# Six unread products behind each burst of value products in a decoder layer's cross-attention

## The chip, the cores and the metric

One core of one Trainium2 chip runs the whole kernel. The metric is device time in microseconds (us), the median of several executions; a profiled execution has its own time, and the span is the part of it between the first and the last instruction that the profiler saw.

## The reference

The input is 64 sequences of 64 tokens with 256 features. A pre-norm decoder layer is computed in three parts, each added to its input: self-attention with rotary embedding (16 heads on 4 key heads), cross-attention with a context, and a mixture of experts with a shared expert. Only the cross-attention bears on this change. There batch, channels and length are taken from the tensor as it stands, so the 64 tokens are the channels and the 256 features are the positions:

```python
def _L0_xattn_ref(q, k, v, gamma):        # q, k, v: (64, 64, 256)
    qh = q.reshape(B, 8, 8, 256)          # 8 heads of 8 channels
    kh, vh = k.reshape(...), v.reshape(...)
    qk = einsum('bhdq,bhdl->bhql', qh, kh) / sqrt(8)
    ret = einsum('bhql,bhdl->bhdq', softmax(qk), vh)
    return gamma * ret.reshape(B, 64, 256)

x = x + _L0_xattn_ref(_layernorm(x), ctx, ctx, gamma)
```

Each sequence has 8 heads with a 256 by 256 matrix of scores from products over only 8 channels.

## The kernel before

`build` (line 1956) runs three blocks one after the other: self-attention (`block_a`), cross-attention (`block_b`, line 683) and experts (`block_c`). Each has one instruction stream for each engine, ordered by hand, with semaphores between the engines.

**Tiling of block_b.** The unit is a step: one subtile t, which is four heads of one sequence. 64 sequences with two subtiles each make 128 steps. A pair is two sequences, or four steps; `body` (line 1083 for TensorE) is unrolled over eight steps (UN = 8) and holds two pairs; the first round and the last two are written out and the rounds between run in a loop. The four heads k of a step lie in four groups of 32 partitions. 24 of the 32 rows hold the f16 parts of the 8 channels, and one more row holds the negated row maximum, so that the product of scores comes out with the maximum taken off.

**Passes over the scores.** The scores are made twice. Three steps ahead (AHEAD = 3), `maxima_scores` (line 1018) writes them with queries on the partitions into banks 0 and 1 in turn, and VectorE takes the maximum of each row (`reduce_max`, line 952, instruction on line 956). `transpose_max` (line 1054) brings the eight columns of maxima of a step into bank 2, rows 0 to 3, columns 0 to 255. ScalarE copies those four rows as f16 (`copy_max`, line 898) and its DMA queue inserts them in the stationary tile (`insert_max`, line 904). In the step itself `scores` (line 1033) writes the scores transposed into banks 3 to 5, and ScalarE takes the exponential into `pr` (line 926). One step later `products` (line 1040) multiplies the probabilities in f32 with the values: for each half l of the keys, four products of 32 columns each, one for each head j, go into the four row quarters of bank 6. This is the burst of value products, at k = 1 (l = 0) and at k = 3 (l = 1). In step t they belong to step t - 1. A column of ones beside the values gives the denominators. ScalarE copies the numerators (line 912), TensorE transposes them into bank 7 (line 1060), VectorE divides (line 959), TensorE transposes the result back (line 1068) and VectorE adds it to x (line 971).

**Order on TensorE.** For each k of a step: wait for VectorE (`m_red`, two banks for the maxima) and for ScalarE's exponentials (`e_exp`), at k = 0 also for the inserted maxima (`m_in`) and, every second step, for POOL's conversions (`y_cv`, `k_cv`, lines 1013 and 1014); four score products; at k = 1 the transposes of the maxima; at k = 1 and k = 3 the burst of value products; at k = 2 in odd steps the transposes of the numerators and in every fourth step (t % 4 = 2) those of the output.

**The other engines.** VectorE reduces four banks per step and has, in some steps, statistics (k = 2, t % 4 = 0), a division (k = 3, t odd), the addition of the output (k = 3, t % 4 = 2) and a normalisation (end of t % 4 = 3). ScalarE has four exponentials, one copy of maxima with its DMA, and every second step a copy of numerators. POOL converts the two stationary tiles of the steps to come. SyncE loads the context, stores the normalised y and reads it back stacked, and loads the weights of block_c.

The tile `ident` is the 128 by 128 f32 identity that all the transposes use.

Of the kernel before, what the change touches and what calls it, by code (L numbers as in the profile page):

```python
# [21 lines left out]
F16 = mybir.dt.float16  # L22
# [25 lines left out]
XH, XD, XJ = 8, 8, 4  # L48
# [634 lines left out]
def block_b(nc, X, ident, WCh, WCl, a):  # L683
# [4 lines left out]
    with ExitStack() as ctx:  # L688
# [7 lines left out]
        Q = D  # L696
# [21 lines left out]
        B = [ctx.enter_context(nc.psum_tensor(f"b_bank{n}", [P, 512], F32)) for n in range(8)]  # L718
# [20 lines left out]
        def in_loop(eng, body):  # L739

            body(0, True, 2)
            with eng.Fori(1, ROUNDS - 2) as i:
                body(i, False, 2)
            body(ROUNDS - 2, False, 1)
            body(ROUNDS - 1, False, 0)
# [8 lines left out]
        def max_comes(t, first, last):  # L754

            return not (first and t == 0) and not (last and t - 1 + AHEAD >= UN)
# [247 lines left out]

        @block.tensor
        def _(pe):
            def head_rows(j):
                return slice(32 * j, 32 * j + 32)

            def maxima_bank(i, t, k):  # L1010
                r, g = t // 2 % RING, 4 * (UN * i + t) + k
                if k == 0 and t % 2 == 0:
                    pe.wait_ge(y_cv, 4 * i + t // 2 + 1)
                    pe.wait_ge(k_cv, 4 * i + t // 2 + 1)
                if not (isinstance(g, int) and g < 2):
                    pe.wait_ge(m_red, g - 1)

            def maxima_scores(t, k, q):
                r, h, rows = t // 2 % RING, t % 2, head_rows(k)
                ins = nc.tensor.matmul(B[k % 2][:, q * Q:(q + 1) * Q], yst[rows, r, h, q * P:(q + 1) * P],  # L1020
                                       kst[rows, r, h * Q:(h + 1) * Q], start=True, stop=True)
                if q == 1:
                    ins.then_inc(m_mm, 1)

            def scores_bank(s, t, k):
                g = 4 * s + k
                if k == 0:
                    pe.wait_ge(m_in[t % 4], 4 * (s - t % 4) + 16)
                ago = AGO[t % 2][k]
                if not (isinstance(g, int) and g < ago):  # L1030
                    pe.wait_ge(e_exp, g - ago + 1)

            def scores(t, k, l):
                r, h, rows = t // 2 % RING, t % 2, head_rows(ORDER[k])
                ins = nc.tensor.matmul(B[3 + TURN[t % 2][k]][:, l * Q:(l + 1) * Q], kst[rows, r, h * Q + l * P:h * Q + (l + 1) * P],  # L1035
                                       yst[rows, r, h, :], start=True, stop=True)
                if l == 1:
                    ins.then_inc(e_mm, 1)

            def products(i, t, l):  # L1040
                v, h, par = t // 2 % 2, t % 2, t // 4 % 2
                if l == 0:
                    pe.wait_ge(e_exp, 4 * (UN * i + t) + 4)
                if l == 0 and t % 4 == 0:
                    pe.wait_ge(v_cv, 2 * i + t // 4 + 1)
                if l == 0 and h == 0:
                    pe.wait_ge(pv_ok, 4 * i + t // 2)
                for j in range(XJ):
                    ins = nc.tensor.matmul(B[6][32 * j:32 * j + 32, h * Q:(h + 1) * Q], vst[:, par, l, v, XJ * h + j, :],  # L1049
                                           pr[:, 4 * (t % 2) + j, l * Q:(l + 1) * Q], start=l == 0, stop=l == 1)  # L1050
                if l == 1:
                    ins.then_inc(pv, 1)

            def transpose_max(s, t):
                pe.wait_ge(m_red, 4 * s + 4)
                for q in range(2):
                    ins = nc.tensor.transpose(B[2][0:XJ, q * P:(q + 1) * P], mx[:, t % 4, XJ * q:XJ * q + XJ], ident[:, :])
                ins.then_inc(m_tr, 1)

            def transpose_numerators(b, par):  # L1060
                pe.wait_ge(pv_ok, b + 1)
                for h in range(2):
                    for t in range(2):
                        o = (2 * h + t) * P
                        ins = nc.tensor.transpose(B[7][:, o:o + P], num[:, par, h * Q + t * P:h * Q + (t + 1) * P], ident[:, :])
                ins.then_inc(n_tr, 1)

            def transpose_output(p):
                pe.wait_ge(r_ok, 2 * p + 2)
                for t in range(2):  # L1070
                    ins = nc.tensor.transpose(B[7][:, t * P:(t + 1) * P], ret[:, t].rearrange("p b c -> p (b c)"), ident[:, :])
                ins.then_inc(r_tr, 1)

            for s in range(AHEAD):
                for k in range(XJ):
                    maxima_bank(0, s, k)
                    for q in range(2):
                        maxima_scores(s, k, q)
                if s >= 1:
                    pe.wait_ge(m_row, s)  # L1080
                transpose_max(s, s)

            def body(i, first, left):
                last = left == 0
                for t in range(UN):
                    s = UN * i + t
                    more = not (last and t + AHEAD >= UN)
                    divides = t % 2 == 1 and not (first and t < 3)
                    outputs = t % 4 == 2 and not (first and t < 6)
                    for k in range(XJ):  # L1090
                        if more:
                            maxima_bank(i, t + AHEAD, k)
                        scores_bank(s, t, k)
                        for half in range(2):
                            if more:
                                maxima_scores(t + AHEAD, k, half)
                            scores(t, k, half)
                        if k == 1 and max_comes(t, first, last):
                            pe.wait_ge(m_row, s - 1 + AHEAD)
                            transpose_max(s - 1 + AHEAD, (t - 1 + AHEAD) % UN)  # L1100
                        if k % 2 == 1 and not (first and t == 0):
                            products(i if t else i - 1, (t - 1) % UN, k // 2)
                        if k == 2 and (divides or outputs):
                            if divides:
                                if t % 4 == 1:
                                    pe.wait_ge(r_ok, 4 * i + (t - 3) // 2)
                                elif not first or t > 3:
                                    pe.wait_ge(x_new, 2 * i + (t - 7) // 4 + 1)
                                transpose_numerators(4 * i + (t - 3) // 2, ((t - 3) // 2) % 2)
                            else:  # L1110
                                transpose_output(2 * i + (t - 6) // 4)

            in_loop(pe, body)
            for l in range(2):
                products(ROUNDS - 1, UN - 1, l)
            pe.wait_ge(r_ok, SEQS - 1)
            transpose_numerators(SEQS - 1, 1)
            transpose_output(PAIRS - 1)
# [942 lines left out]
```

## Time and profile before

| what | us |
|---|---|
| median of 3 runs (lowest to highest) | 1739.66 (1735.85 to 1740.77) |
| the profiled execution, its own time | 1737.09 |
| its span | 1735.3 |
| TensorE busy in the span | 1526.3 |
| VectorE, ScalarE, POOL busy | 1159.1, 861.6, 843.0 |
| mean granted clock of TensorE | 0.929 |

The span leaves out under 2 us of the execution. Busy times of the engines overlap. The granted clock is a share of 2.4 GHz.

### The profile page before, as it was taken

To read this page: it belongs to the slowest core of one execution; us is meant where nothing else is said; L and a number is where in the kernel's file an instruction comes from. 1 tells how busy PE (TensorE), PEld (TensorE's weight loads), DVE (VectorE), ACT (ScalarE), POOL (GpSimd) and SP (SyncE) were. 2 spreads that over 40 slices of the span, in tenths; PEclk is the share of its full clock that TensorE was granted. 3 is DMA by queue.
4 is the path that set the end of the run, shared out by engine and by line. 5 is a ranking of instruction groups with operands and counts; after the bars stand their busy time and mean duration, and the time that the engine had idled before them with its cause. 6 is when DMAs were issued, how large, how long until landed. Compare 5 with 4: busy or idle time off the path is not lost. (4 is left out here: it accounts for less than half of the span.)

```text
span 1735.3 us, 38700 instructions
## 1 busy us (share of the span) xinstructions
PE 1526.3 (88%) x12491; PEld 840.6 (48%) x12491; DVE 1159.1 (67%) x2465; ACT 861.6 (50%) x1733; POOL 843.0 (49%) x958
## 2 busy tenths in 40 slices
PE   6999999999899999966898898888897896799998
PEld 3565656565565656551232222223233564566645
DVE  7657475756656475736887878878876985566643
ACT  4434334442525243434677767767775431455532
POOL 1343424241524234246667666767652677244464
PEclk9999999999999999986888978978888999899999
DMA  6000000000000000002333233332310122343278
GB/s 224 1 1 1 1 0 0 0 0 0 0 0 0 0 0 0 1 30 69 91 99 97 73 92 87 89 99 81 87 57 13 48 84 93 113 122 119 78 131 176
DMA packets 57640, 97.93 MB, mean 56 GB/s; under 512 B 7904, under 2 KB 42720, under 8 KB 57536
## 3 DMA queue, kind: packets, MB, share of 16 engines
q1 hardware_dynamic: 41216, 69.10, 13.6%
q0 software_dynamic: 15312, 27.44, 6.2%
q8 instruction: 50, 0.82, 0.2%
q10 hardware_dynamic: 1024, 0.26, 0.1%
q14 instruction: 38, 0.31, 0.1%
HBM read 69.09 MB, written 27.56 MB: 56 GB/s over the span
## 5 line engine op out<-in xcount | busy, mean ns | idle before, releaser
L956 DVE TENSOR_REDUCE b_mx<-b_bank 128x2 f32<-128x512 f32 x512 | 338.5, 689 | 107.1 <-PE b_bank L1020 103.7
L926 ACT ACTIVATE b_pr<-b_bank 128x512 f32<-128x512 f32 x512 | 293.4, 596 | 146.0 <-PE b_bank L1035 139.5
L1020 PE MATMUL b_bank<-b_kst,b_yst 32*128 32x256 f16 x1024 | 194.1, 305 | 84.0 <-POOL b_yst L829 32.3
L233 POOL TENSOR_TENSOR a_at<-a_a,a_at 128x512 f16<-128x512 f32 x128 | 146.2, 1164 | 239.6 <-ACT a_at L321 239.6
L406 DVE TENSOR_TENSOR a_qcs<-a_bank,a_tabq 128x512 f32<-128x512 f32 x256 | 162.7, 682 | 93.7 <-PE a_bank L107 93.6
L1035 PE MATMUL b_bank<-b_yst,b_kst 32*128 32x256 f16 x1024 | 193.3, 303 | 0.0
L1049 PE MATMUL b_bank<-b_pr,b_vst 128*32 128x256 f32 x2048 | 191.3, 451 | 0.9 <-ACT b_num L912 0.5
L1020 PEld LDWEIGHTS b_bank<-b_kst,b_yst 32*128 32x128 f16 x1024 | 55.0, 95 | 261.6 <-DVE b_mx L956 81.9
L105 PE MATMUL a_bank<-a_wh,a_at 128*128 128x256 f16 x512 | 140.0, 274 | 8.3 <-POOL a_at L233 8.2
L107 PE MATMUL a_bank<-a_wh,a_at 128*128 128x256 f16 x512 | 139.6, 273 | 0.0
L106 PE MATMUL a_bank<-a_wl,a_at 128*128 128x256 f16 x512 | 139.5, 273 | 0.0
L227 POOL TENSOR_TENSOR a_pr<-a_pr,a_sm 128x512 f32<-128x512 f32 x64 | 65.8, 1051 | 137.5 <-DVE a_sm L430 137.5
L1328 POOL DMA_INDIRECT y_parts<-c_z,c_destu x71 | 68.1, 959 | 114.8 <-ACT c_z L1473 110.2
L564 PE MATMUL a_bank<-a_qcs,a_kt 128*64 128x256 f32 x1024 | 119.1, 386 | 0.0
L318 ACT ACTIVATE a_a<-a_bank 128x512 f32<-128x512 f32 x128 | 72.3, 596 | 90.6 <-PE a_bank L596 84.2
L105 PE MATMUL a_bank<-a_xth,a_wh 128*128 128x512 f16 x256 | 99.7, 389 | 2.4 <-DVE a_kmul L393 1.7
L107 PE MATMUL a_bank<-a_xth,a_wl 128*128 128x512 f16 x256 | 99.6, 389 | 0.0
L106 PE MATMUL a_bank<-a_xtl,a_wh 128*128 128x512 f16 x256 | 99.4, 388 | 0.0
L285 ACT ACTIVATE a_st<-a_bank 128x512 f32<-128x512 f32 x64 | 38.2, 597 | 123.0 <-PE a_bank L564 123.0
L564 PEld LDWEIGHTS a_bank<-a_qcs,a_kt 128*64 128x64 f32 x1024 | 71.3, 139 | 46.9 <-issue 14.7
L219 POOL TENSOR_TENSOR a_kext<-a_kmul 128x512 f32<-128x512 f32 x32 | 41.5, 1297 | 104.4 <-DVE a_kmul L393 104.4
L840 POOL TENSOR_TENSOR b_kst<-b_c,b_hm 128x512 f16<-128x512 f32 x64 | 74.0, 1156 | 13.4 <-POOL b_hm L836 6.8
(208 smaller groups left out, 3642.2 us busy)
## 6 DMA issues: line engine op xcount, KB each, us to landing
b_c<-in_ctxS SPq DMA_DIRECT2D x32, 512.0 KB, 6.7
b_y<-y_rows SPq DMA_DIRECT2D x128, 96.0 KB
c_z<-z_slots SPq DMA_DIRECT2D x71, 132.0 KB
x_res<-y_parts POOLq DMA_DIRECT2D x16, 512.0 KB, 6.7
b_wst<-in_wC SPq DMA_DIRECT2D x14, 512.0 KB, 7.2
a_at<-in_wA SPq DMA_DIRECT2D x10, 512.0 KB, 7.3
x_res<-in_x SPq DMA_DIRECT2D x8, 512.0 KB, 9.1
y_rows<-b_y SPq DMA_DIRECT2D x32, 128.0 KB
```

The costliest lines, as they stand in the source:

```text
L105: nc.tensor.matmul(out, stat[0], mov[0], start=start, stop=False)
L106: nc.tensor.matmul(out, stat[0], mov[1], start=False, stop=False)
L107: return nc.tensor.matmul(out, stat[1], mov[0], start=False, stop=stop)
L233: nc.gpsimd.tensor_tensor(head_cols(aTl, kv, p), pair_cols(a32[:, p % 2]), head_cols(aTh, kv, p), ALU.subtract).then_inc(a_lo, 1)
L406: ins = nc.vector.tensor_tensor(qCS[:, kv % 2, c, r].rearrange("p (b l) -> p b l", l=L), q, table, ALU.mult)
L564: ins = nc.tensor.matmul(B[2 + u][rows, pp * 256:(pp + 1) * 256], kT[:, p, kv, c, rows], qCS[:, kv % 2, c, :, p * P + 64 * s:p * P + 64 * ...
L840: nc.gpsimd.tensor_tensor(kst[:, r, :], src, hm[:, 1], ALU.subtract).then_inc(k_cv, 1)
L926: nc.scalar.activation(pr[:, 4 * (t % 2) + ORDER[k], :], B[3 + TURN[t % 2][k]][:, :], ACT.Exp, scale=1.0 / (S_Y * S_C * float(np.sqrt(XD)) ...
L956: nc.vector.tensor_reduce(out=mx[:, t % 4, k::XJ].unsqueeze(2), in_=B[k % 2][:, :].rearrange("p (t l) -> p t l", t=2), axis=AX.X, op=ALU.m ...
L1020: ins = nc.tensor.matmul(B[k % 2][:, q * Q:(q + 1) * Q], yst[rows, r, h, q * P:(q + 1) * P], kst[rows, r, h * Q:(h + 1) * Q], start=True, ...
L1035: ins = nc.tensor.matmul(B[3 + TURN[t % 2][k]][:, l * Q:(l + 1) * Q], kst[rows, r, h * Q + l * P:h * Q + (l + 1) * P], yst[rows, r, h, :], ...
L1049: ins = nc.tensor.matmul(B[6][32 * j:32 * j + 32, h * Q:(h + 1) * Q], vst[:, par, l, v, XJ * h + j, :], pr[:, 4 * (t % 2) + j, l * Q:(l + ...
```

## The change

A view `fill` of the identity as f16 is made: 128 partitions, 256 columns. Read in that way, each 1.0 is a pair of f16 numbers, 0 and 1.875, and all else is zero. `keep_busy` issues six products with it: stationary 128 by 32 (a column quarter j of the view), moving 128 by 256 (the whole view), for j = 1, 2, 3 and for the two halves c of bank 2. Their output is rows 32 to 127 of bank 2, of which `transpose_max` uses rows 0 to 3 only. Nobody reads them and no semaphore is raised. `keep_busy` is called behind every burst of value products in the rounds, twice in each step but the first: 254 calls, 1524 products.

```diff
         @block.tensor
         def _(pe):
+            fill = ident[:, :].bitcast(F16)
+
             def head_rows(j):
                 return slice(32 * j, 32 * j + 32)
+
+            def keep_busy():
+                for c in range(2):
+                    for j in range(1, XJ):
+                        nc.tensor.matmul(B[2][32 * j:32 * j + 32, c * Q:(c + 1) * Q], fill[:, 32 * j:32 * j + 32], fill[:, :], start=True, stop=True)
...
                         if k % 2 == 1 and not (first and t == 0):
                             products(i if t else i - 1, (t - 1) % UN, k // 2)
+                            keep_busy()
```

## Rows read from the trace of the kernel before

**Rows 1.** Stretch: length, busy PE, PEld, DVE, ACT, POOL; clock, DMA share, GB/s.

```profile
800.00:1304.00 504.00, 443.07 (x4545) 146.51 (x4546) 401.26 (x800) 357.56 (x702) 339.82 (x421) 0.85 0.29 84
```

**Rows 2.** The transposes of the maxima, line 1057: durations (ns), first and last start.

```profile
L1057 PE MATMUL b_bank<-ident,b_mx x256: 269/272/421, 792.0 to 1303.7; 128*4 128x128 f32 x128
```

**Rows 3.** Timeline of TensorE, 928 to 944 us: start, length, line, idle before.

```profile
928.55 0.38 PE L1057 MATMUL b_bank<-ident,b_mx 128*4 128x128 f32 x2
...
932.34 0.28 PE L1020 MATMUL b_bank<-b_kst,b_yst 32*128 32x256 f16 x1 [0.60 <-DVE b_mx L956]
...
932.66 0.38 PE L1057 MATMUL b_bank<-ident,b_mx 128*4 128x128 f32 x2
...
935.98 0.38 PE L1057 MATMUL b_bank<-ident,b_mx 128*4 128x128 f32 x2
936.29 0.64 PE L1049 MATMUL b_bank<-b_pr,b_vst 128*32 128x256 f32 x8
936.86 0.28 PE L1020 MATMUL b_bank<-b_kst,b_yst 32*128 32x256 f16 x1
...
936.98 0.27 PE L1020 MATMUL b_bank<-b_kst,b_yst 32*128 32x256 f16 x1
...
939.05 0.38 PE L1057 MATMUL b_bank<-ident,b_mx 128*4 128x128 f32 x2
...
943.55 0.28 PE L1020 MATMUL b_bank<-b_kst,b_yst 32*128 32x256 f16 x1 [1.75 <-DMA b_yst<-b_mrow]
...
943.98 0.27 PE L1057 MATMUL b_bank<-ident,b_mx 128*4 128x128 f32 x1
```

**Rows 4.** Timeline of TensorE at the low clock, 1194 to 1200 us.

```profile
1194.08 0.59 PE L1057 MATMUL b_bank<-ident,b_mx 128*4 128x128 f32 x2
1194.60 1.08 PE L1049 MATMUL b_bank<-b_pr,b_vst 128*32 128x256 f32 x8
1195.61 0.39 PE L1020 MATMUL b_bank<-b_kst,b_yst 32*128 32x256 f16 x1
...
1199.29 0.59 PE L1057 MATMUL b_bank<-ident,b_mx 128*4 128x128 f32 x2
```

**Rows 5.** Busy time by stretch, ahead of and after two falls of the clock.

```profile
916.00:942.00 26.00, 23.17 (x266) 8.27 (x266) 23.29 (x47) 21.60 (x42) 19.24 (x24) 0.98 0.36 100
942.00:944.00 2.00, 0.45 (x9) 0.25 (x10) 0.83 (x5) 0.00 (x0) 1.50 (x3) 1.00 0.20 81
944.00:954.00 10.00, 9.16 (x76) 2.57 (x74) 6.49 (x14) 6.66 (x13) 9.08 (x12) 0.51 0.31 92
...
850.00:852.00 2.00, 1.40 (x20) 0.38 (x16) 1.90 (x5) 1.93 (x4) 1.67 (x3) 1.00 0.21 64
852.00:858.00 6.00, 6.00 (x46) 1.90 (x48) 3.42 (x9) 3.63 (x7) 2.92 (x5) 0.50 0.34 100
```

**Rows 6.** Who waited for whom, TensorE, 800 to 1304 us: total, times, longest.

```profile
PE b_bank L1020 <- DVE b_mx L956: 26.6, 52, 1.7
PE b_bank L1020 <- DMA b_yst<-b_mrow: 19.4, 15, 1.9
PE b_bank L1020 <- POOL b_yst L829: 11.1, 10, 2.0
```

**Rows 7.** Windows of 2 us: the clock's first rise, the first and last fall.

```profile
810.00:812.00 2.00, 1.82 (x24) 0.30 (x16) 0.83 (x3) 0.87 (x3) 1.76 (x3) 0.73 0.00 0
...
834.00:836.00 2.00, 1.40 (x16) 0.52 (x18) 0.89 (x2) 0.94 (x2) 1.67 (x4) 0.74 0.08 31
...
1288.00:1290.00 2.00, 1.90 (x20) 0.60 (x22) 1.29 (x2) 1.33 (x3) 2.00 (x2) 0.74 0.00 0
```

**Rows 8.** A burst's weight loads and products in the timeline; its loads as a group.

```profile
907.42 0.16 PEld L1049 LDWEIGHTS b_bank<-b_pr,b_vst 128*32 128x32 f32 x8 [0.21 <-issue]
...
907.43 0.64 PE L1049 MATMUL b_bank<-b_pr,b_vst 128*32 128x256 f32 x8
...
L1049 PEld LDWEIGHTS b_bank<-b_pr,b_vst 128*32 128x32 f32 x1168 | 24.7, 116 | 39.1 <-issue 36.2 <-ACT b_num L912 1.6 <-ACT b_pr L926 1.3
```

## The prediction

> **What bounds the kernel now.** I read the stretches first [rows 1]. The fills exist only in the cross-attention, whose loop fills 504 us (800 to 1304) of the 1735.3 us span. TensorE is busy there 443 us of 504, VectorE 401, ScalarE 358, and TensorE's mean granted clock is 0.85. The clock has two levels, 0.5 (1.2 GHz) and 1.0 (2.4 GHz), so a mean of 0.85 is 30% of the stretch, 151 us, at the low level. Outside the cross-attention nothing is changed.
>
> The unit of the loop is one step (one subtile t of `body`), marked by one pair of maxima transposes: 256 records are 128 steps [rows 2], so some 125 steps lie in the 504 us, 4.03 us each. Then I read single steps in the timeline. At the full clock, four steps of one pair go 928.55, 932.66, 935.98, 939.05, 943.98 (a little behind the row at 943.55): 4.11, 3.32, 3.07 and 4.93 us [rows 3]. The 3.32 and the 3.07 are TensorE back to back. The 4.11 holds waits for VectorE, the last of them 0.60 us; VectorE also divides, normalises and takes statistics in steps 3 and 0 of a pair. The 4.93 holds 1.75 us for the DMA that inserts the maxima. At the low clock TensorE is back to back too, and the step takes 1199.29 - 1194.08 = 5.21 us [rows 4].
>
> So three regimes follow one another: TensorE bound at low clock (5.21), TensorE bound at high clock (3.07 to 3.32), and VectorE or a late insertion at high clock. 151 us at 5.21 us are 29 steps; the other 96 steps have 353 us, 3.68 each. What TensorE did before a fall is in the windows [rows 5]: 23.17 of 26 us busy at clock 0.98, then 0.45 of 2 us, then ten microseconds at 0.51; and in another place 1.40 of 2, with no large hole, then six microseconds at 0.50. Idle time costs twice: once by itself, once by the slow stretch behind it.
>
> **What the change adds.** Behind each burst of value products come six f16 products of 256 columns, three column quarters side by side, twice. There are two bursts per step in 127 steps: 254 bursts, 1524 products. They carry no wait and no semaphore; no engine reads what they write. They lie in TensorE's queue ahead of the next maxima and scores, so VectorE and ScalarE get those later. Nothing goes to SP, POOL or a DMA queue.
>
> - **Price of a burst, high clock.** The trace has no f16 product with 128 rows by 32 columns. The nearest rows: the value products, four column quarters in f32, last 0.64 us as a group of 8 records, and the next scores start 0.57 us after them [rows 3]; one serial product of 256 columns in f16 is the 0.12 us between two score products of the same rows (936.86 and 936.98) [rows 3]. If the three quarters run side by side as the four of the value products do (8 records in 0.57 us are 0.07 each, under the 0.12 of one serial f16 product of as many columns, so they run side by side), a burst is 2 x 0.12 = 0.24 us. In series it is 6 x 0.12 = 0.72 us; shorter than 0.24 nothing supports. I take 0.24, since the value products have the same quarters and start the fills in their own array shape. TensorE has +0.48 per step.
> - **At the low clock** the same columns take twice as long: the value products go from 0.57 to 1.01 us (1194.60 to 1195.61) [rows 4], a factor 1.8. So 0.46 per burst, and since TensorE is back to back there, all of it shows: 5.21 + 0.92 = 6.13 us.
> - **What covers them at the high clock.** Step 0 takes 4.11 us though it has fewer products than the 3.07 us step behind it, so it has over 1 us of waits for VectorE [rows 3], so its two bursts cost nothing unless VectorE itself is fed later. Steps 1 and 2 (3.32, 3.07) have no slack in TensorE, but VectorE's share of that time sits in the same loop, so nearly all of 0.48 shows in each. In step 3 the insertion's wait takes it: its DMA is issued by ScalarE in step 2 and lands by its own time, so fills before it shorten a wait of 1.75. Over the whole loop those waits are 19.4 us for the insertion, 26.6 for VectorE and 11.1 for POOL [rows 6], 57 us for 254 x 0.24 = 61 us of fills. I take 0.9 us of 1.92 per four steps less a little for the waits that shrink, 0.18 per step: 3.68 + 0.18 = 3.86 us. The bounds are 0 (everything slips into waits) and +0.48 (nothing does).
> - **The maxima in the same bank.** ScalarE reads rows 0 to 3 of that bank, the fills write rows 32 to 127. No row shows two engines in one bank at once; I take nothing, upper bound 0.24 us per step if the copy had to stand behind a burst (30 us).
> - **What the clock gives back.** No row prices it directly. If the low stretches vanished apart from the loop's first 11 us (up to 811 the clock is low from the block's start), the count would be 11 us at low clock and all else at 3.86; if they stayed, 151 us. Windows of 2 us through the loop show the clock drop twenty times, between the first row shown and the last, for some 7 us each [rows 7]. In about eight of them TensorE had only waits of some 0.6 us around a full stream, as at 850 [rows 5]; there fills put work in. In the others there is a hole of 1 to 2 us that the fills only shorten. I take it that the eight go, that half of the other twelve do, and that the six that stay last 5 us instead of 7, since a fuller TensorE should be back up sooner: 11 + 6 x 5 = 41 us at the low clock.
>
> **Sum.** 41 / 6.13 = 6.7 steps; the other 118.3 at 3.86 are 456.6 us; together 497.6 against 504: 6.4 us less. The clock alone, at unchanged prices, would give (29 - 6.7) steps x (5.21 - 3.68) = 34 us; 118.3 x 0.18 = 21 us and 6.7 x 0.92 = 6 us go back to the fills. The profiled execution took 1737.09 us (span 1735.3), 2.6 us under the median of the runs, 1739.66. Taken from the median: 1733.3.
>
> **A rule that speaks against it.** In the trace the eight weight loads of a value burst start at 907.42 and are over after 0.16 us, while the products of the same 128 rows stream from 907.43 for 0.64 us [rows 8]: loads for the second half slip under products of the same rows. The Trainium skill, page "TensorE: Matmul & The Clock Gate", section "The mechanism", says that a weight load overlaps products in flight only when its row group differs, and every fill uses all rows. By that rule the sum above would lose its gain, and the trace does not agree with it.
>
> **Rivals.**
> 1. *The fills don't move the clock* (chance 0.2). They are cheap in time but perhaps do not count, being three quarters of the array and mostly zeros, or the falls hang on the large holes, which have no fill in them. For: 0.45 us busy of 2 before a fall [rows 5] cannot be filled by work that itself sits behind the wait. Then 151 us stay: 151/6.13 = 24.6 steps, 100.4 x 3.86 = 387.5, together 538.5: +34.5, 1774 us. This ends on the other side; it decides from where more than about 60 us stay at the low clock: each of them costs 1 - 3.86/6.13 = 0.37 us.
> 2. *The clock holds nearly always and waits swallow most fills* (0.15): 11 us low (1.8 steps), 123.2 steps at 3.78 = 465.7; together 476.7, -27: 1712 us. For: the waits [rows 6] are as large as the fills together. Against: steps 1 and 2 have none.
> 3. *The second half's loads wait for the first half's stream* (0.07). A load of the value products is 0.12 us [rows 8], so a burst is 2 x (0.12 + 0.12) = 0.48 and TensorE has +0.96 per step, of which 0.5 shows (two steps of four in full, less the shortened waits): 118.9 steps at 4.18 are 497, plus 41: 538, +34: 1774 us. It is the mechanism of the page above.
> 4. *All six in series* (0.03): 0.72 x 2 = 1.44 per step on a TensorE that needs 3.1: 4.5 us per step, 125 x 4.5 = 563, +59: 1798 us.
> 5. *The change does little on either account* (0.05): holes fall and clock lasts just so that it is equal, 1740 us.
>
> The forecast has 0.5. Of it, with a spread of 12 us either way for the 0.18 (118 steps at 0.08 to 0.28) and the 41, 0.28 is over 0.3% (5.2 us, what a measurement of this kernel can tell from no change) faster, 0.14 within, 0.08 slower. With the rivals: faster 0.28 + 0.15 = 0.43; within 0.14 + 0.05 = 0.19; slower 0.08 + 0.2 + 0.07 + 0.03 = 0.38. Cases of both signs hold most of the chance; the likeliest one's own range is 1721 to 1746. The range for 8 in 10 reaches from rival 2 with some of its lower bound to rival 1: 1706 to 1776.
>
> **What would show it.** In the changed profile: the mean clock of the loop (0.85 before) above 0.93 in the forecast, 0.85 in rival 1; step times at full clock of 3.55 to 3.8 where 3.07 and 3.32 stood, the 4.11 unchanged, low-clock steps of about 6.1; the next scores 0.81 us after the start of the value products instead of 0.57 (1.05 in rival 3, 1.29 in rival 4); waits for the insertion under 19.4 us. I am wrong in the clock term if the clock stays at 0.85, wrong in the price term if the distance is over 0.9 us, and wrong in the cover if the full-clock step rises by 0.4 or more.

## The result, and the profile after

The changed kernel takes 1720.19 us (median of 9 runs, 1713.70 to 1727.08) against 1735.85 us for the kernel before in the same series (9 runs, 1729.93 to 1743.87). The ratio is 0.9896, with a 95% interval of 0.9869 to 0.9924: faster by 1.04%, some 18 us by the ratio (the two medians lie 15.7 us apart). The profiled execution has a span of 1716.2 us, 19.1 us less than before.

First the page of the changed kernel: the header and two lines of the slices, then the fills as a group (out<-in, shapes, count, busy us, mean ns, idle before).

```profile
span 1716.2 us, 41748 instructions
...
PE 1519.0 (89%) x14015; PEld 887.4 (52%) x14015; DVE 1157.8 (67%) x2465; ACT 861.9 (50%) x1733; POOL 842.6 (49%) x958
...
PEclk9999999999999999995999999999998999899999
...
L1015 PE MATMUL b_bank<-ident 128*32 128x256 f16 x1524 | 101.9, 276 | 0.0
```

The 1524 products that were announced are there, and VectorE, ScalarE and POOL have the busy time and the instructions that they had. In the clock line only the nineteenth slice, where the cross-attention starts, is low; the two slices at 8 lie behind the loop.

The loop of the cross-attention, to be read beside [rows 1] and [rows 2] (columns as there; line 1064 is line 1057 of before):

```profile
800.00:1283.00 483.00, 432.37 (x6021) 192.99 (x6022) 400.39 (x800) 356.98 (x700) 337.88 (x420) 0.98 0.31 88
```

```profile
L1064 PE MATMUL b_bank<-ident,b_mx x256: 269/272/418, 790.7 to 1283.1; 128*4 128x128 f32 x128
```

The first transposes of the maxima start at 790.7 us (792.0 before), the last at 1283.1 (1303.7 before): the loop has lost 19.3 us, the whole difference of the spans. Its mean clock went from 0.85 to 0.98. The rounded 0.98 would leave 19 us at the low level; the four places where the clock is low can be taken singly (columns as above):

```profile
800.00:810.00 10.00, 8.56 (x82) 2.63 (x86) 6.86 (x12) 6.21 (x12) 7.72 (x12) 0.52 0.31 93
880.00:886.00 6.00, 5.38 (x58) 2.41 (x58) 3.26 (x7) 3.04 (x7) 5.50 (x7) 0.72 0.36 89
1027.00:1033.00 6.00, 5.86 (x64) 2.57 (x66) 3.40 (x8) 2.83 (x6) 3.45 (x5) 0.72 0.29 80
1190.00:1200.00 10.00, 9.49 (x98) 3.58 (x96) 6.33 (x14) 6.42 (x12) 6.74 (x9) 0.66 0.36 106
```

A stretch of 10 us at a mean of 0.52 is at the low level for 2 x 0.48 x 10 = 9.6 us; the others give 3.4, 3.4 and 6.8. So 23 us are left of 151: some 9.5 of the block's start and 13.6 in three falls.

Now single steps, in the timeline of TensorE at full clock, beside [rows 3]:

```profile
927.90 0.38 PE L1064 MATMUL b_bank<-ident,b_mx 128*4 128x128 f32 x2
...
930.23 0.64 PE L1056 MATMUL b_bank<-b_pr,b_vst 128*32 128x256 f32 x8
930.69 0.40 PE L1015 MATMUL b_bank<-ident 128*32 128x256 f16 x6
931.02 0.28 PE L1027 MATMUL b_bank<-b_kst,b_yst 32*128 32x256 f16 x1
...
931.11 0.26 PE L1027 MATMUL b_bank<-b_kst,b_yst 32*128 32x256 f16 x1
...
931.43 0.38 PE L1064 MATMUL b_bank<-ident,b_mx 128*4 128x128 f32 x2
...
934.72 0.38 PE L1064 MATMUL b_bank<-ident,b_mx 128*4 128x128 f32 x2
...
938.63 0.28 PE L1027 MATMUL b_bank<-b_kst,b_yst 32*128 32x256 f16 x1 [0.73 <-DMA b_yst<-b_mrow]
...
939.07 0.38 PE L1064 MATMUL b_bank<-ident,b_mx 128*4 128x128 f32 x2
...
942.55 0.28 PE L1027 MATMUL b_bank<-b_kst,b_yst 32*128 32x256 f16 x1 [0.96 <-DVE b_mx L956]
...
943.00 0.38 PE L1064 MATMUL b_bank<-ident,b_mx 128*4 128x128 f32 x2
```

Three things are to be seen. From the value products (930.23) to the next scores (931.02) it is 0.79 us, before it was 0.57: a burst of fills costs TensorE 0.22 us, so the three quarters do run side by side. The steps are 3.53, 3.29, 4.35 and 3.93 us, in place of 3.32, 3.07, 4.93 and 4.11. And the 3.32 became 3.53, 0.21 more, though two bursts of 0.22 lie in it. Before, the scores of k = 1 had to wait for VectorE behind those of k = 0, in the middle of what the timeline shows as an unbroken stream. The weight loads of before show that wait:

```profile
935.35 0.09 PEld L1020 LDWEIGHTS b_bank<-b_kst,b_yst 32*128 32x128 f16 x1 [0.41 <-issue]
...
935.63 0.09 PEld L1020 LDWEIGHTS b_bank<-b_kst,b_yst 32*128 32x128 f16 x1 [0.17 <-DVE b_mx L956]
```

From the loads of k = 0 to those of k = 1 it was 0.28 us, and between their products 0.31; after the change the products are 0.09 apart (931.02 to 931.11), as VectorE had the length of the fills in which to finish. Half of the fills' time lies under a wait that the timeline gives no idle time for in the products' rows, since their spans run into each other.

The low clock, beside [rows 4]; only three falls are left after the start, and this is in the longest:

```profile
1193.09 1.08 PE L1056 MATMUL b_bank<-b_pr,b_vst 128*32 128x256 f32 x8
...
1194.53 0.39 PE L1027 MATMUL b_bank<-b_kst,b_yst 32*128 32x256 f16 x1
```

1.44 us instead of 1.01: a burst of fills costs 0.43 us here. The waits of TensorE in the loop, beside [rows 6]:

```profile
L1027 PE MATMUL b_bank<-b_kst,b_yst 32*128 32x256 f16 x996 | 161.1, 275 | 50.7 <-DVE b_mx L956 25.9 <-DMA b_yst<-b_mrow 18.9 <-POOL b_yst L829 4.6
```

They are 49 us in sum after 57 before, but before they lay mostly in the 353 us at full clock and now in 460: per microsecond at full clock they fell from 0.16 to 0.11. Single holes shrank likewise: TensorE waited for the insertion 15 times for 19.4 us, 1.9 us at most, and now 23 times for 18.9 us, 1.4 at most. No gap between products is longer than 1.5 us in the loop, where nine were before; but 15 gaps over 1 us are left of 19, and only three falls of twenty.

The nine runs of the changed kernel say how much the clock is worth. Each run's time goes with its mean clock over the whole execution: 1713.70 and 1714.92 us at 0.970 and 0.971, 1727.08 and 1726.21 at 0.962 and 0.961. A clock lower by 0.009 is some 31 us more at the low level and costs 12 us, 0.4 us for each. That is a correlation and no experiment, but the price is close to the one that the prediction worked out (0.37).

### The profile page after: what moved, and what is told of

The parts are those of the page before. It is cut to its first block and busy times, and to the rows that moved or that the text cites. A ratio compares the mean times of both kernels' runs of the same rounds, so it can differ in the third digit from the quotient of the medians.

```text
span 1716.2 us, 41748 instructions
## 1 busy us (share of the span) xinstructions
PE 1519.0 (89%) x14015; PEld 887.4 (52%) x14015; DVE 1157.8 (67%) x2465; ACT 861.9 (50%) x1733; POOL 842.6 (49%) x958
## 5 line engine op out<-in xcount | busy, mean ns | idle before, releaser
L1027 PE MATMUL b_bank<-b_kst,b_yst 32*128 32x256 f16 x1024 | 167.1, 279 | 73.6 <-DVE b_mx L956 28.2
L1042 PE MATMUL b_bank<-b_yst,b_kst 32*128 32x256 f16 x1024 | 166.7, 277 | 0.0
L1056 PE MATMUL b_bank<-b_pr,b_vst 128*32 128x256 f32 x2048 | 166.4, 397 | 0.3 <-ACT b_num L912 0.3
L1015 PE MATMUL b_bank<-ident 128*32 128x256 f16 x1524 | 101.9, 276 | 0.0
L285 ACT ACTIVATE a_st<-a_bank 128x512 f32<-128x512 f32 x64 | 38.2, 597 | 121.2 <-PE a_bank L564 121.2
```

The lines of the kernel that those rows point to most:

```text
L1015: nc.tensor.matmul(B[2][32 * j:32 * j + 32, c * Q:(c + 1) * Q], fill[:, 32 * j:32 * j + 32], fill[:, :], start=True, stop=True)
```

## The experiments

Theory A: the columns that the fills stream keep TensorE's clock up, and their price at full clock is 0.22 us per burst, of which less than half shows. Rival B: the clock is a bystander; a slower TensorE meets its late transfers later and waits less. Rivals on what counts: the time in which something streams, the part of the array in use, or the data. All kernels below start from the changed one and compute the whole layer. Medians and ratios are against runs of the kernel before on the same chip. A loop's clock is that of one profiled execution, and where this was not a typical one the median clock over all runs (of the whole execution) stands beside it; the kernel before has 0.928 to 0.934 there, the change 0.967 to 0.969.

**One set of three fills instead of two.**

```diff
-                for c in range(2):
+                for c in range(1):
```

> One set of three fill products behind each burst instead of two (half the fill columns). Theory A (the clock is held by the added products, and each set costs TensorE 0.11 us of which about half shows): the loop's clock stays above 0.93 and the time is 1714 to 1726 us, about equal to the changed kernel. Rival B (the gain is not the clock but that a slower TensorE meets fewer late transfers): the gain goes by the added time, so half of it, 1726 to 1732 us, whatever the clock. Rival C (a threshold in the activity): half the columns are not enough, clock 0.85 to 0.90, 1735 us or more.

Measured: 1727.76 us, ratio 0.9941 (0.9913 to 0.9968), just outside what theory A gave it (the kernel before, too, was 1.5 us slower in this series). The loop's clock:

```profile
800.00:1300.00 500.00, 443.07 (x5281) 174.12 (x5280) 396.73 (x800) 355.76 (x700) 339.46 (x420) 0.90 0.30 85
```

0.90 over 500 us is some 97 us at the low level, with fourteen falls, ten of them right behind a gap of over 1.1 us. But the profiled execution took 1734.07 us, 6 us over the median, at a clock of 0.946, and the ten runs have a median of 0.954. Over a whole execution that is 250 us at the low level before, 159 with one set and 114 with two (in the change's own series): in a typical run the first half of the columns wins back some 90 us and the second some 45. The time fits rival B as well, so this run does not decide between them.

**One column quarter instead of three, streaming as long.**

```diff
-                    for j in range(1, XJ):
+                    for j in range(1, 2):
```

> Only column quarter 1 is filled, twice in a row: two products behind each burst instead of six, streaming as long as before (2 x 0.11 us) but in one quarter of the array's columns. If the clock goes by the time in which anything streams: clock above 0.95 and 1716 to 1724 us, as the changed kernel. If it goes by the part of the array in use: the price stays and the clock falls back to 0.87 to 0.92, 1735 to 1755 us. Rival B (delay alone helps): 1716 to 1724 us with the clock back at 0.85 to 0.90.

Measured: 1722.68 us, ratio 0.9915 (0.9881 to 0.9949), loop clock 0.97:

```profile
800.00:1288.00 488.00, 433.71 (x5042) 188.44 (x5040) 402.65 (x803) 356.51 (x701) 341.50 (x423) 0.97 0.31 87
```

Two products do what six do, within the intervals. The part of the array in use does not matter here; four of the six products of the change are superfluous, but they cost next to nothing either, since the three quarters run at once: from the value products to the next scores it is 0.78 us here and 0.79 in the change.

**Twelve fills instead of six.**

```diff
                             keep_busy()
+                            keep_busy()
```

> Twelve products behind each burst. The clock has little left to gain (0.98 in the loop), so this shows the price alone: the next scores 1.00 to 1.02 us after the start of the value products instead of 0.79, step of 3.53 us becomes 3.9 to 4.0. Theory A: 1745 to 1765 us, clock 0.98 or more. If waits still cover most of it: 1722 to 1735 us.

Measured: 1737.04 us, ratio 0.9996 (0.9971 to 1.0021): the whole gain is spent. The next scores come 1.01 us after the value products, as expected:

```profile
931.14 0.64 PE L1056 MATMUL b_bank<-b_pr,b_vst 128*32 128x256 f32 x8
931.60 0.61 PE L1015 MATMUL b_bank<-ident 128*32 128x256 f16 x12
932.15 0.28 PE L1027 MATMUL b_bank<-b_kst,b_yst 32*128 32x256 f16 x1
```

```profile
800.00:1300.00 500.00, 475.92 (x7518) 239.78 (x7516) 405.92 (x800) 361.37 (x701) 339.35 (x421) 0.99 0.31 85
```

The clock is at 0.99, without a single fall behind the block's start, and had little left to give, so this is nearly the price alone: 254 bursts of 0.22 us are 56 us of TensorE, and 17 us more show (1737 against 1720). Some 13 us fewer at the low level than in the change hide about 5 us of the price (an estimate, at 0.37 us for each), so 22 of 56 us show, 40%. My estimate of 1745 to 1765 was too high; waits cover some 60%. It also speaks against rival B: TensorE's waits for the insertion fell from 18.9 to 5.3 us in this kernel and the time rose.

**Fills only where TensorE waits anyway.**

```diff
-                            keep_busy()
+                            if t % 4 in (3, 0):
+                                keep_busy()
```

> Six fill products as in the change, but only behind the bursts of steps 3 and 0 of each pair, where TensorE waits for VectorE, the exponentials or the inserted maxima; none in steps 1 and 2. Theory A: steps 1 to 2 and 2 to 3 go back from 3.53 and 3.28 to 3.31 and 3.07 us; if the clock holds (above 0.95) the time is 1706 to 1716 us, better than the changed kernel; if steps 1 and 2 need their fills, clock 0.88 to 0.93 and 1720 to 1735 us.

Measured: 1728.42 us, ratio 0.9949 (0.9908 to 0.9991), loop clock 0.91, so 92 us at the low level of 502. (This profile, too, is of an execution above the median, 1735.73 us; the median clock of the runs is 0.954, as with one set.) Steps 1 and 2 went back to 3.32 and 3.07 us, but the clock fell fourteen times instead of three, and TensorE waited 27.3 us for the insertion instead of 18.9. So dropping the fills of the steps without slack loses most of the gain. Whether it is their place that counts is not shown: this kernel has half the fills, as the one with one set has, and both come to the same time, the same clock and fourteen falls.

**A hold-up without columns, short.** Nine products of 8 columns.

```diff
-                for c in range(2):
+                for c in range(3):
                     for j in range(1, XJ):
-                        nc.tensor.matmul(B[2][..., c * Q:(c + 1) * Q], ..., fill[:, :], ...)
+                        nc.tensor.matmul(B[2][..., 8 * c:8 * c + 8], ..., fill[:, 0:8], ...)
```

> Nine products of 8 columns behind each burst instead of six of 256: TensorE is held up (by issue and change of weights, perhaps 0.1 to 0.25 us, read from the distance between value products and next scores) but streams next to nothing. Theory A (streamed columns hold the clock): clock in the loop back at 0.83 to 0.88, 1735 to 1750 us. Rival B (the delay alone gives the gain, by shorter waits for late transfers): 1718 to 1726 us, clock up without the columns.

Measured: 1732.99 us, ratio 1.0005 (0.9982 to 1.0028), loop clock 0.83 in the profiled execution, the slowest of the ten; their median clock is 0.936, and that of the kernel before on this chip 0.934. As theory A has it the clock is not held, but the hold-up was only 0.06 us (0.63 us from value products to scores instead of 0.57), too little to be fair to rival B. Hence the next.

**The same, as long as the change's.** 27 products of 8 columns (`range(9)`).

> 27 products of 8 columns behind each burst: a hold-up of about 0.2 us, nearly that of the change (0.22), with 72 columns per quarter instead of 512. The nine of the earlier run held TensorE up by 0.06 us per burst only. Theory A (streamed columns hold the clock): the price without the gain, low clock for 100 us or more of the loop, 1740 to 1765 us. Rival B (delay is what helps): low clock 20 to 40 us, 1715 to 1725 us.

Measured: 1752.14 us, ratio 1.0108 (1.0052 to 1.0163): slower than the kernel before by 1%. Three rows of its timeline at full clock, then its loop and a stretch of it:

```profile
956.91 0.64 PE L1056 MATMUL b_bank<-b_pr,b_vst 128*32 128x256 f32 x8
957.37 0.38 PE L1015 MATMUL b_bank<-ident 128*32 128x8 f16 x27
957.69 0.28 PE L1027 MATMUL b_bank<-b_kst,b_yst 32*128 32x256 f16 x1
```

```profile
800.00:1327.00 527.00, 484.58 (x11284) 253.74 (x11287) 405.49 (x803) 361.72 (x705) 337.92 (x419) 0.86 0.28 81
...
1056.00:1086.00 30.00, 29.26 (x468) 13.15 (x471) 17.55 (x36) 16.12 (x31) 16.66 (x21) 0.50 0.29 85
```

From value products to scores it is 0.78 us, against 0.79 in the change: the same hold-up, 0.21 us, to within 0.01 (at the low clock it is 0.22, and 0.43 in the change). TensorE's waits for the insertion fell as rival B has it (9.2 us in all after 18.9 in the change), and only nine gaps over 1 us are left in the loop. But the clock falls eleven times, once for 30 us, and the loop's clock is 0.86, so some 150 us at the low level, as before. (The four runs have a median clock of 0.939 over the whole execution, the kernel before on this chip 0.929: in a typical run the small products may win back some 30 us, where the change wins back 138.) This decides it. The delay without the columns is a loss of 18 us; the delay with them is a gain of 16 to 18. Rival B is refuted. It also shows that the clock does not hold merely because the waits become shorter. The last row warns the reader: TensorE counts as busy for 29.26 of 30 us and yet stays at 0.50. The record of a product of 8 columns lasts 0.166 us and that of one of 256 columns 0.273, so a row's length says little of how much was streamed.

**Zeros as data.** Both operands a tile of zeros, set once.

```diff
-            fill = ident[:, :].bitcast(F16)
+            fill = blank[:, :]
+            pe.wait_ge(blanked, 1)
```

> The change with an all-zero tile in place of the identity as both operands. If the clock goes by streaming, not by data: as the changed kernel, 1715 to 1725 us, loop clock 0.95 or more. If zeros count for less: clock 0.90 or less, 1735 us or more.

Measured: 1719.68 us, ratio 0.9917 (0.9891 to 0.9943), loop clock 0.97. All zeros do as well as the identity. Dense data were not tried, and the identity itself is nearly all zeros.

**More fills at the holes, fewer elsewhere.** `keep_busy(sets)`, with the number of sets of three as argument:

```diff
-                            keep_busy()
+                            keep_busy(2 if t % 4 in (3, 0) else 1)
```

> Two sets of three fills behind the bursts of steps 3 and 0, one set in steps 1 and 2 of a pair. Theory A: TensorE's steps 1 and 2 cost 3.42 and 3.18 us instead of 3.53 and 3.28; clock between that of one set everywhere and the change, about 0.95; 1716 to 1724 us, no clear gain over the change. If only the bursts beside the waits matter: clock 0.97 or more and 1712 to 1716 us.

> Two sets in steps 3 and 0, one in steps 1 and 2, again, against the change on the same chip: 0.988 to 0.992 of the kernel before, 1 to 5 us under the change.

and with 3 in place of 2 (the third set writes the first half of the bank again):

> Three sets of three fills behind the bursts of steps 3 and 0, one set in steps 1 and 2. Theory A (the clock is already held, so more only costs): against two and one, step 3 rises from 3.53 to about 3.75 us, waits of steps 0 take the rest: 1718 to 1728 us. If the last falls are worth it: under 1715 us.

The changed kernel stood beside them each time:

> The changed kernel again on the same chip as the three others: 1714 to 1727 us, 0.987 to 0.992 of the kernel before. It is what the three are compared with.

> The changed kernel beside it: 0.989 to 0.993 of the kernel before.

| kernel | us | ratio (95%) |
|---|---|---|
| two and one sets, first time | 1717.29 | 0.9912 (0.9874 to 0.9950) |
| the change beside it | 1721.57 | 0.9931 (0.9901 to 0.9961) |
| two and one sets, second time | 1717.65 | 0.9917 (0.9886 to 0.9948) |
| three and one sets | 1718.10 | 0.9918 (0.9892 to 0.9943) |
| the change beside them | 1714.04 | 0.9907 (0.9871 to 0.9942) |

Once the mix was ahead by 4 us, once behind by 4. No arrangement beats the change by what can be measured; three quarters of the fills do as well as all of them. The second run of the mix was expected 1 to 5 us under the change and was not.

## Why the prediction was right or wrong

The forecast was 1733 us, 6.4 us under the kernel before; it became some 16 (by the medians) to 18 less (by the ratio). The direction, the mechanism and the kind of sum were right, and the time lies in the range, but the gain forecast is under half of the real one. The range (1706 to 1776) held a loss of 2% as well, and only 0.43 of the chances stood on faster, so that the time lies in it says little; the terms say more. By the steps of the sum:

- **Price of a burst, high clock.** 0.24 said, 0.22 measured. Right, and so was putting rivals 3 and 4 low: 0.79 us to the next scores, not 1.05 or 1.29. The loads of the second set start at the same moment as the first products and slip under them, as those of the value products do [rows 8].

```profile
930.22 0.16 PEld L1056 LDWEIGHTS b_bank<-b_pr,b_vst 128*32 128x32 f32 x8 [0.21 <-issue]
930.47 0.33 PEld L1015 LDWEIGHTS b_bank<-ident 128*32 128x32 f16 x6
```

The six fill loads begin at 930.47, while the value products of the same 128 rows run until 930.87, and end 0.33 us later, while the fills run from 930.69 on. The rule of the Trainium skill that I weighed (page "TensorE: Matmul & The Clock Gate", section "The mechanism": overlap only with another row group) is not borne out by these rows. The same section also lets a load go ahead into a background weight buffer, which no row here can show.
- **Price at the low clock.** 0.46 said, 0.43 measured.
- **What covers them.** 3.86 us per full-clock step said, as 3.68 + 0.18; about 3.80 measured. By the same way of reckoning, 23 us at 5.21 + 0.86 = 6.07 are 3.8 steps, and the other 121.2 steps have 460 us, 3.80 each, +0.12. Taken directly, from the distances between the transposes wherever a whole step lies at full clock (71 steps before, 117 after), steps 1, 2, 3 and 0 take 3.32, 3.35, 3.62 and 4.11 us on average before, and 3.53, 3.67, 3.93 and 4.11 after. The mean of the four goes from 3.60 to 3.81: +0.21. Steps that touch a fall are left out there, before more than after, and they hold large waits, so the true rise lies between the two figures. The 0.18 was about right, then, but by two misses that cancel, and that is luck. I read steps 1 and 2 as TensorE back to back and let nearly all of 0.48 show there. It was 0.21 and 0.32; in step 1 the wait for VectorE between k = 0 and k = 1, which the products' rows hide, took half. And I let step 3 pay nothing, from one step with a wait of 1.75 us for the insertion; but such waits are only 15 in the loop's 31 pairs [rows 6], and step 3 pays 0.32. Over 121 steps, 3.86 instead of 3.81 is 6 us.
- **The maxima in the same bank.** Taken at nothing, and rightly: the copy of line 902 has a median of 357 ns before and after, and 110 of its 128 records overlap records of fills.
- **What the clock gives back.** This is the term that was mis-sized most. 41 us at the low level said, 23 measured; 18 us at 0.37 us each are 7 us. I let six of the twelve falls behind holes of 1 to 2 us stay, 30 us; three stayed, with 13.6. The holes themselves shrank, since fills ahead of the insertion come out of its wait (1.3 us on average before, 0.8 after), and I had used this for the price and not for the clock. But that alone is not the cause: the 27 small products shorten the waits further and the clock falls eleven times, while the change keeps 15 of 19 gaps over 1 us and falls three times. What the runs show is that with the columns streamed most holes of 1 to 1.4 us have no fall behind them; why is open. 7 and 6 us are most of the 14 by which the loop came out under the sum (483 against 497.6 us).
- **Rivals.** Rival 1 (the fills don't move the clock) said that they might not count, being mostly zeros or a part of the array. Neither holds: one quarter and zeros do the same. Its other reason, that the large holes have no fill in them, has something to it: with one set ten of fourteen falls stand behind such a hole. Rival 2 (1712 us, chance 0.15) had the step nearly right (3.78 said, 3.81 measured) and the low stretches too short (11 us said, 23 measured). The result lies between it and the forecast.
- **What would show it.** I asked for a clock above 0.93: 0.98. Steps of 3.55 to 3.8 in place of 3.07 and 3.32: 3.53 and 3.29, lower. The 4.11 unchanged: it is, on average. Waits for the insertion under 19.4: 18.9, though in a third more time at full clock.

What stays open: why a hole lets the clock fall in one place and not in another, and whether the amount of fills or their place decides between one set and two; no run lies between but the mixed ones. The spread from run to run (1713.7 to 1727.1) goes with the granted clock, as the result shows; why the clock differs between executions of one kernel was not looked at.

## What to carry to other kernels

Where TensorE waits often and briefly, look at the granted clock of that stretch before the busy share, and price the low level: here 30% of the loop at 5.2 instead of 3.7 us per step. Unread products behind real ones in the same array shape held the clock up here for the price of their columns; one narrow product at a time was enough, as long a delay without columns was pure loss, and twice as many ate the gain. Where the time of a kernel spreads from run to run, take its clock over all runs: one profiled execution can be 6 to 12 us from the median, and its clock with it. To see what such work costs, look for waits in the rows of the weight loads too, since the rows of the products run into each other and hide them.

## What the runs showed of the hardware that was not expected

- Fills of 256 columns in three column quarters, in one quarter (loop clock 0.97) and of all zeros (0.97) lift the loop's clock alike, from 0.85; 27 products of 8 columns that hold TensorE up just as long (0.21 us) leave it at 0.86.
- The time of one kernel goes with its granted clock from run to run: 1713.70 us at 0.970, 1727.08 at 0.962.
- TensorE can stay at the low level for 30 us while its rows show it busy for 29.26 of them; the record of a product of 8 columns is 0.166 us long, over half of the 0.273 us of one of 256.
- Six f16 products of 256 columns in three column quarters take 0.22 us at full clock, and 0.43 at the low one; 27 of 8 columns take 0.21 us, so a product of 8 columns costs some 8 ns when three quarters alternate.
- ScalarE reads rows 0 to 3 of a bank while TensorE writes rows 32 to 127 of it without a change in its 357 ns (110 of 128 copies overlap fills).
